# Gated cross-attention with an FFN decoded from a lookup table: a third score buffer, scores on two row halves of the array, DMA in place of TensorE transposes, FFN products on GpSimd

## The chip, the cores and the metric

One core of one Trainium2 chip. The metric is the device time of one execution in microseconds, median of three runs of the kernel before: 380.76 us (380.30 to 381.57).

## What is computed

1,024 rows of 256 features (4 x 256 tokens), attending to 1,024 context rows. Cut to what matters:

```python
def xattn(x, cond):                     # 16 heads of 16
    q = (x @ Wq + bq) / sqrt(16)        # per (row, head): round to 255 levels of its own largest value
    k, v = split(cond @ Wkv + bkv)      # k per (row, head), v per column over all rows
    attn = softmax(q @ k.T)             # 1024 x 1024 for each head, over ALL 1024 keys
    attn = fq_unsigned(attn)            # round to 255ths of the row's largest
    return (attn @ v) @ Wp + bp
def ffn(x):                             # 256 -> 688 -> 256; each weight is lut[index], 16 entries
    return (silu(x @ gate.T) * (x @ up.T)) @ down.T
x = x + tanh(g0) * xattn(layernorm(x), ctx)
x = x + tanh(g1) * ffn(layernorm(x))
```

## The kernel before, in words

The work on queries goes in 8 tiles of 128 rows (`t`), and in each over 16 heads (`h`); a pair is a **unit**, `u = 16 t + h`, 128 in all. Every engine has its own hand-written order: a loop over the units that does the unit's own step and then `beside(t, h)`, which issues the slower work of other tiles at fixed `h`.

**One unit.** TensorE multiplies one head's queries (128 rows of contraction: `keysT` holds the four fp16 parts of two heads, `queriesT` has zeros for the other head) with 1,024 keys, two matmuls of 512 columns into one of two score buffers `S` (L933). VectorE takes the row minimum of the negated scores, the bias (L697, `max_unit`). ScalarE exponentiates, rounds to 16-bit integers `probs` and sums (L438, `exp_unit`). The SyncE queue transposes `probs` by DMA into `probsT` (L262), and TensorE multiplies with `vint` four units later (L960, `times_v`, `LAG` = 4). `scores(u + 1)` waits until exp `u - 1` has freed its buffer; exp `u` waits until the transpose of `u - 4` has landed.

**Beside the units**, for tiles `t + 1`, `t - 1` and `t - 2`: project the queries (L877), quantise them (VectorE and GpSimd, `quantise_q`), transpose them on TensorE (L863) and copy them out (`store_even_qT` L430 on ScalarE, `store_odd_qT` L631 on VectorE); normalise the attention output, transpose (L943), project (L991), add the residual, normalise the row in 15 steps on VectorE (L744 to L748 are its Newton steps), transpose (L951); the FFN: gate and up products in six chunks (L1010), `tanh` on ScalarE (L471), two products on VectorE (L757, L760), `down` in three parts at h = 12, 13, 14 (L1022), result and store (L764, L255).

**Decoding the FFN weights.** Indices come in three matrices. For each: load `idx_sb`, convert on GpSimd (L290), write them to DRAM (`idx_dram`, 344 KB), read them back so that eight groups of 16 partitions hold the same 16 rows (`spread`, L239, eight DMAs of 16 partitions, 2.75 MB), compare on VectorE (`mark_places`, L667, two per piece) and sum with the table's entries on TensorE (`decode_weights`, L979, up to 60 matmuls of 16 columns per piece). 30 pieces, one per unit from unit 0; pieces 0 to 8 need matrix 0, 9 to 17 matrix 1, 18 to 29 matrix 2. The SyncE queue waits for the write of each matrix before it issues its spread; matrices 0 and 1 ahead of the unit loop, and the write of matrix 2 is waited for there too; the spread of matrix 2 follows the transpose of unit 8.

```python
for m in range(MATS):                               # L241 on, on SyncE
    sp.wait_ge(s["idx16_ready"], m + 1)
    ...
    sp.wait_ge(kept[m], 16)
    if m < 2:
        spread_indices(m)
```

**Ahead of the loop**, keys are projected in four blocks of two 128-row groups, quantised on VectorE, split into fp16 parts, transposed on TensorE (L852) and copied by ScalarE (L384); v likewise (L918, L489).

## Time and profile before

| | |
|---|---|
| median of 3 runs | 380.76 us |
| the profiled execution | 382.19 us, its span 380.4 us |
| mean granted TensorE clock | 0.812 of full |
| busy: PE, DVE, ACT, POOL | 288.9, 272.4, 198.4, 48.9 us |
| DMA packets' share of the 16 engines | 72.9% for the SyncE queue |

How to read it: busy times are shares of an average over four stages with different limits: preparation to 50.5 us (the first scores), decoding beside tiles 0 and 1 to 170.5 us (the exp of unit 32), steady tiles 2 to 7 to 355.1 us (the exp of unit 127), and the tail. A tile in the steady stretch takes 30.9 us. The granted clock has two levels, 1.2 GHz (shown as 0.5) and 2.4 GHz (1.0). PE is TensorE's matmuls, PEld its weight loads, DVE VectorE, ACT ScalarE, POOL GpSimd, SPq the SyncE queue.

### The profile page before, as it was taken

Reading aid. Unit: us, or ns where it says so; the run is one execution under the profiler, and the core shown is the slowest. Engines: PE = TensorE matmul, PEld = TensorE weight load, DVE = VectorE, ACT = ScalarE, POOL = GpSimd, SP = SyncE. Lnnn points to the kernel's source line nnn. Section 1 sums busy time; section 2 is a strip of 40 time slices with the busy share of each in tenths; the row PEclk is TensorE's granted clock in tenths of the full one; section 3 lists DMA queues with packets and bytes.
Section 4 is the critical chain, followed back from the end, with each engine's and each line's share of the span. In section 5 each row is a group of like instructions: output and inputs, shape, how many; then the busy total and the mean of one; then the engine's idle time right before and its main releaser. Section 6 shows DMA issues by size and latency. Waiting matters only on the chain.

```text
span 380.4 us, 9359 instructions
## 1 busy us (share of the span) xinstructions
PE 288.9 (76%) x3752; PEld 220.0 (58%) x3752; DVE 272.4 (72%) x627; ACT 198.4 (52%) x372; POOL 48.9 (13%) x83
## 2 busy tenths in 40 slices
PE   7766555449804999997888878788788778877887
PEld 7446534237603778755666656575476566565766
DVE  0799475428802878867698798879879879879463
ACT  1176412125501546466577576757757757757411
POOL 5121143006000003000300210030030030000000
PEclk9998756555655558758699699899989989989999
DMA  7779889979999946556669959766776856778700
GB/s 230 239 167 131 104 173 118 113 131 142 157 115 111 141 99 107 121 94 139 97 145 153 140 127 136 170 114 136 180 113 138 154 127 151 144 148 140 126 14 14
DMA packets 141930, 50.37 MB, mean 132 GB/s; under 512 B 136768, under 2 KB 140224, under 8 KB 141504
## 3 DMA queue, kind: packets, MB, share of 16 engines
q1 hardware_dynamic: 139936, 48.35, 72.9%
q10 hardware_dynamic: 1952, 1.44, 1.3%
q8 instruction: 29, 0.48, 0.6%
q14 instruction: 13, 0.11, 0.1%
HBM read 14.11 MB, written 2.11 MB: 43 GB/s over the span
## 4 chain that ended last, share of the span: by engine, by line
PE 39%; DMA 25%; DVE 17%; issue 13%; ACT 3%; SPq 2%; POOL 0%; DVEq 0%; ACTq 0%
DMA idx_dram<-idx 14%; PE S L933 10%; DVE vTint L697 10%; PE W L1010 8%; DMA probsT<-probs 8%; PE W L979 7%; PE W L991 4%; DMA idx_sb<-idx 3%; PE O L960 3%; PE W L1022 2%; ACT probs L438 2%; SPq L239 2%; PE W L877 2%; PE S L1010 1%; PE PT L951 1%
## 5 line engine op out<-in xcount | busy, mean ns | idle before, releaser
L438 ACT ACTIVATE probs<-S,ebias 128x1024 uint16<-128x1024 f32 x128 | 142.7, 1115 | 67.1 <-DVE vTint L697 52.4
L697 DVE TENSOR_SCALAR_CACHE_REDUCE vTint<-S 128x1024 f16<-128x1024 f32 x128 | 156.3, 1221 | 25.2 <-PE S L933 23.3
L933 PE MATMUL S<-keysT,queriesT 128*128 128x512 f16 x256 | 91.0, 442 | 30.7 <-ACT probs L438 24.4
L960 PEld LDWEIGHTS O<-vint,probsT 128*128 128x128 f16 x1024 | 46.3, 100 | 50.2 <-issue 17.7
L667 DVE TENSOR_SCALAR hot<-spread,group_sb 128x1280 bf16<-128x1280 bf16 (+3 forms) x60 | 30.8, 555 | 46.7 <-PE W L979 41.1
L979 PE MATMUL W<-pickers,hot 128*128 128x16 bf16 (+1 forms) x1608 | 48.9, 174 | 19.9 <-issue 18.8
L979 PEld LDWEIGHTS W<-pickers,hot 128*128 128x128 bf16 (+1 forms) x1608 | 47.1, 104 | 23.7 <-issue 21.2
L960 PE MATMUL O<-vint,probsT 128*128 128x16 f16 x1024 | 45.9, 172 | 16.5 <-DMA probsT<-probs 12.9
L933 PEld LDWEIGHTS S<-keysT,queriesT 128*128 128x128 f16 x256 | 17.3, 100 | 37.8 <-ACT probs L438 30.7
L321 POOL TENSOR_TENSOR zdiv<-z,zinv 128x256 f32<-128x256 f32 x7 | 4.4, 622 | 220.5 <-DVE zinv L649 220.5
L1010 PE MATMUL W<-yT,wg 128*128 128x128 f32 x160 | 29.5, 313 | 3.0 <-DVE hT L760 2.6
L1010 PEld LDWEIGHTS W<-yT,wg 128*128 128x128 f32 x160 | 26.1, 218 | 7.1 <-DVE hT L760 3.1
L1022 PE MATMUL W<-wd,hT 128*128 128x256 f32 x96 | 25.5, 393 | 3.8 <-DVE queriesT L631 3.2
L1010 PE MATMUL W<-yT,wu 128*128 128x128 f32 x160 | 26.6, 293 | 0.0
L438 ACT ACTIVATION_READ_ACCUMULATOR probs<-S,ebias 128x1 f32 x128 | 25.0, 196 | 0.0
L1010 PEld LDWEIGHTS W<-yT,wu 128*128 128x128 f32 x160 | 23.7, 213 | 0.0
L1022 PEld LDWEIGHTS W<-wd,hT 128*128 128x128 f32 x96 | 17.0, 189 | 7.7 <-DVE queriesT L631 3.6
L471 ACT ACTIVATE hT<-W 128x256 f32<-128x256 f32 x20 | 7.6, 381 | 21.6 <-PE W L1010 21.6
L991 PE MATMUL W<-wp_sb,oT 128*128 128x256 f32 x32 | 14.6, 603 | 0.0
L454 ACT COPY wu<-W 128x160 f32<-128x160 f32 (+1 forms) x9 | 2.6, 287 | 20.4 <-PE W L979 20.4
L454 ACT COPY wg<-W 128x160 f32<-128x160 f32 (+1 forms) x9 | 2.6, 287 | 19.3 <-PE W L979 18.7
L757 DVE SCALAR_TENSOR_TENSOR hT<-hT,W 128x256 f32<-128x256 f32 x20 | 8.2, 409 | 4.8 <-ACT hT L471 4.8
(122 smaller groups left out, 315.2 us busy)
## 6 DMA issues: line engine op xcount, KB each, us to landing
spread<-idx_dram SPq DMA_DIRECT2D x24, 344.0 KB, 14.4
idx_sb<-idx SPq DMA_DIRECT2D x3, 688.0 KB, 13.1
probsT<-probs SPq DMA_TRANSPOSE x128, 2.8
idx_dram<-idx SPq DMA_DIRECT2D x3, 344.0 KB, 22.8
ctxT_sb<-ctxT SPq DMA_DIRECT2D x2, 512.0 KB, 8.7
x_sb<-x SPq DMA_DIRECT2D x1, 1024.0 KB, 10.6
out<-x SPq DMA_DIRECT2D x8, 128.0 KB, 2.0
wkv_sb<-Wkv ACTq DMA_DIRECT2D x2, 256.0 KB, 6.9
```

Source lines behind the costliest of these rows:

```text
L239: sp.dma_start(spread[m % 2][v * IR:(v + 1) * IR, :], idx_dram[m, :, :]).then_inc(in_spread[m], 16)
L438: nc.scalar.activation(probs[u % NPB][:, :], S[u % 2][:, :], ACT.Exp, bias=ebias[u % 2][:, :], scale=-1.0, accum_out=psum_of_exp[t % 2][:, ...
L667: last = nc.vector.tensor_scalar(target, source, group_sb[:, v:v + 1], None, ALU.is_equal)
L697: nc.vector.tensor_scalar(unused[:, u % 2, :], S[u % 2][:, :], math.log(PMAX), None, ALU.add, ALU.min, accum_out=ebias[u % 2][:, :]).then_ ...
L757: nc.vector.scalar_tensor_tensor(h, h, 1.0, group_bank(p, g)[:, 0:FB * P], ALU.add, ALU.mult).then_inc(s["silu_step"], 1)
L877: last = nc.tensor.matmul(W[1][:, 0:C], xnT[:, n, k * P:(k + 1) * P], wq_sb[:, k, :], start=(k == 0), stop=(k == CC - 1))
L933: last = nc.tensor.matmul(S[u % 2][:, c * HALF:(c + 1) * HALF], queriesT[t % 2][:, h, :], keysT[:, h // 2, c * HALF:(c + 1) * HALF], start ...
L960: last = nc.tensor.matmul(O[:, h * D:(h + 1) * D], probsT[u % NB][:, i, :].bitcast(fp16), vint[:, i, h * D:(h + 1) * D], start=(i == 0), s ...
L979: last = nc.tensor.matmul(W[0][0:rows, col:col + IR], hot[i % HOTS][v][:, first:first + rows], pickers[:, v, e, :], start=(v == e == 0), s ...
L991: last = nc.tensor.matmul(W[1][:, 0:C], oT[:, k, :], wp_sb[:, k, :], start=(k == 0), stop=(k == CC - 1))
L1010: last = nc.tensor.matmul(group_bank(p, g)[:, half + j * P:half + (j + 1) * P], w[:, k, c * P:(c + 1) * P], yT[:, k, :], start=(k == 0), s ...
L1022: last = nc.tensor.matmul(W[1][:, 0:C], hT[:, c * P:(c + 1) * P], wd[:, c, :], start=(c == 0), stop=(c == FCH - 1))
```

## The change

The whole program is rewritten around the units; arithmetic on the data stays what it was, but for the order of some sums.

- **Buffers.** PSUM now holds three score buffers `S` and two banks `A` (attention output and the transposes of rows) and `B` (projections, FFN). Units 0 to 31 still use two score buffers, because `S[2]` holds the decoded sums; from unit 32 all three, and `scores(u + 2)` is issued in step `u`, after exp `u - 1`.
- **Scores on two halves.** `keysT` now holds keys 0 to 511 in partitions 0 to 63 and keys 512 to 1023 in 64 to 127 (one head each, four parts), and each of the two matmuls of a unit contracts over 64 rows. The queries are wanted in both halves: `qT` as transposed, and `qU`, a copy with halves swapped by two DMAs.
- **Transposes by DMA.** Keys (4 of 2,048 columns), v (2) and each tile's queries (1,024 columns) go through the SyncE queue. The TensorE transposes and ScalarE/VectorE copies of them are gone. In the loop: queries after unit 7 of a tile, swap after unit 9 (`QSEND`, `QSWAP`).
- **Spread.** One DMA in place of eight. Spread 0 now stands ahead of the last key transpose and both v transposes; matrices 1 and 2 are written and spread from inside the loop (after units 1, 2 and 9).
- **Decode.** One matmul of 48 columns in place of three of 16, one weight load each; ScalarE copies three partial sums out (128 x 480), GpSimd adds them (two operations per piece).
- **FFN.** ScalarE copies gate and up out of PSUM (128 x 512) and then takes the tanh; GpSimd does all three products (`gate_times_up`). `down` is one piece of work at h = 13.
- **Norms.** The Newton steps run on GpSimd (`normalise_x` for the input, 14 small operations twice; `newton`, 9 small ones and the row itself); ScalarE's square root is gone.
- **Biases** of queries and keys by one-row matmuls; `vscale` folded into `wp_sb`.

```diff
+        def score_buffer(u):
+            return S[u % 2] if u < TRIPLE else S[(u - TRIPLE + 2) % 3]
...
+            def spread_indices(m):
+                sp.wait_ge(kept[m], 16)
+                if m >= 2:
+                    sp.wait_ge(s["hot_ready"], len([q for q in PIECES if q[0] <= m - 2]))
+                sp.dma_start(spread[m % 2][:, :], idx_dram[m:m + 1, :, :].broadcast_to([VG, IR, IC])).then_inc(in_spread[m], 16)
-                for v in range(VG):
-                    sp.dma_start(spread[m % 2][v * IR:(v + 1) * IR, :], idx_dram[m, :, :]).then_inc(in_spread[m], 16)
...
+            transpose_keys(0)
+            keep_indices(0)
+            transpose_keys(1)
+            transpose_q(0)
+            transpose_keys(2)
+            swap_q(0)
+            spread_indices(0)
+            transpose_keys(3)
+            transpose_v(0)
+            transpose_v(1)
+            keep_indices(1)
...
+                for c in range(2):
+                    q = (qT, qU)[(c + e) % 2][t % 2]
+                    last = nc.tensor.matmul(score_buffer(u)[:, c * HALF:(c + 1) * HALF], q[c * R:(c + 1) * R, a, :],
+                                            keysT[c * R:(c + 1) * R, h, :], start=True, stop=True)
...
+                    for v in range(VP):
+                        last = nc.tensor.matmul(target, hot[i % HOTS][v][:, first:first + rows], pickers[:, v, :, :],
+                                                start=(v == 0), stop=(v == VP - 1))
...
+                gu = gate_and_up[n % 2]
+                nc.scalar.copy(gu[:, :, :].rearrange("p a b -> p (a b)"), bank).then_inc(s["gate_up_stored"], 1)
+                act.wait_ge(s["gate_up_stored"], n + 1)
+                nc.scalar.activation(hT[:, g * GU_W:(g + 1) * GU_W], gu[:, 0, :], ACT.Tanh, scale=0.5).then_inc(s["tanh_ready"], 1)
...
+            def gate_times_up(p, g):
...
+                pool.tensor_tensor(gu[:, 1, :], gu[:, 0, :], gu[:, 1, :], ALU.mult).then_inc(s["gated_ready"], 1)
+                pool.wait_ge(s["tanh_ready"], n + 1)
+                pool.tensor_scalar(h, h, 1.0, 1.0, ALU.add, ALU.mult).then_inc(s["gated_ready"], 1)
+                pool.wait_ge(s["gated_ready"], 2 * n + 2)
+                pool.tensor_tensor(h, h, gu[:, 1, :], ALU.mult).then_inc(s["h_ready"], 1)
```

The fixed places in a tile now (h of the unit): on TensorE the query projection of the next tile at 0, gate and up chunks at 2, 3, 5, 6, 10, 11, output transpose at 5, output projection at 8, `down` at 13, row transpose at 14. On ScalarE the queries' copy at 1, gate and up at 3, 6, 11, the output copy at 5, the row copy at 14. On VectorE the queries' scale at 2, the output's normalisation at 4, residual and statistics at 9 and 10, the result at 15. On GpSimd the quantisation at 3, 4, 5, the FFN products at 4, 7, 12 and Newton at 11.

**The SyncE queue from the first spread on.** Before (`probsT` and, in the change, `work` are both the transposed probabilities' buffers):

```order
L245 DMA idx_sb<-idx 128x1376
L246 DMA idx_dram<-idx 128x1376
L239 DMA spread<-idx_dram 16x11008 x8
L245 DMA idx_sb<-idx 128x1376
L246 DMA idx_dram<-idx 128x1376
L239 DMA spread<-idx_dram 16x11008 x8
L246 DMA idx_dram<-idx 128x1376
L262 DMA_TRANSPOSE probsT<-probs 128x8x128 x9
L239 DMA spread<-idx_dram 16x11008 x8
```

Now:

```order
L283 DMA spread<-idx_dram 128x1x11008
L251 DMA_TRANSPOSE keysT<-work 128x16x128
L256 DMA_TRANSPOSE vint<-vTint 128x8x128 x2
L274 DMA idx_dram<-idx 128x1376
L277 DMA idx_sb<-idx 128x1376
L306 DMA_TRANSPOSE work<-work 128x8x128 x2
L283 DMA spread<-idx_dram 128x1x11008
L306 DMA_TRANSPOSE work<-work 128x8x128
L274 DMA idx_dram<-idx 128x1376
L306 DMA_TRANSPOSE work<-work 128x8x128 x7
L283 DMA spread<-idx_dram 128x1x11008
```

One of three spreads stood behind a transpose before; now all three have transposes right behind them.

**TensorE at h = 12 to 14 of a steady tile.** Before:

```order
L933 MATMUL S<-keysT,queriesT 128x512 x2
L960 MATMUL O<-vint,probsT 128x16 x8
L1022 MATMUL W<-wd,hT 128x256 x2
L933 MATMUL S<-keysT,queriesT 128x512 x2
L1022 MATMUL W<-wd,hT 128x256 x2
L960 MATMUL O<-vint,probsT 128x16 x8
L933 MATMUL S<-keysT,queriesT 128x512 x2
L951 MATMUL PT<-ident,yn 128x128 x2
L1022 MATMUL W<-wd,hT 128x256 x2
```

Now:

```order
L896 MATMUL A<-vint,work 128x16 x8
L937 MATMUL B<-wd,hT 128x256 x6
L880 MATMUL S<-keysT,qT 128x512
L880 MATMUL S<-keysT,qU 128x512
L896 MATMUL A<-vint,work 128x16 x8
L902 MATMUL A<-ident,yn 128x128 x2
```

The three parts of `down` have become one, and it stands between the scores of two units and ahead of the row transpose that ScalarE copies in the next unit.

**ScalarE in a steady tile**, from the exp of h = 15 of the tile before to h = 7. Before:

```order
L438 ACTIVATE probs,psum_of_exp<-S,ebias 128x1024 x5
L471 ACTIVATE hT<-W 128x256
L438 ACTIVATE probs,psum_of_exp<-S,ebias 128x1024 x2
L460 ACTIVATE oT<-PT,vscale 128x128 x2
L438 ACTIVATE probs,psum_of_exp<-S,ebias 128x1024 x2
L471 ACTIVATE hT<-W 128x256
```

Now:

```order
L561 ACTIVATE work,psum_of_exp<-S,ebias 128x1024 x3
L535 ACTIVATE qz<-B 128x256
L561 ACTIVATE work,psum_of_exp<-S,ebias 128x1024 x2
L593 COPY gate_and_up<-B 128x512
L595 ACTIVATE hT<-gate_and_up 128x256
L561 ACTIVATE work,psum_of_exp<-S,ebias 128x1024 x2
L577 COPY oT<-A 128x256
L561 ACTIVATE work,psum_of_exp<-S,ebias 128x1024
L593 COPY gate_and_up<-B 128x512
L595 ACTIVATE hT<-gate_and_up 128x256
```

Each tanh has a copy ahead of it, the queries' copy stands in the unit after their projection, and the second copy of gate and up in the unit of its own chunk, as the first.

## Rows read from the trace of the kernel before

**Rows 1.** Sums by stage, 0.00 to 380.40 us; the first row names the columns.

```profile
core 0: us, PE busy (x) PEld busy (x) DVE busy (x) ACT busy (x) POOL busy (x), PEclk, DMA share, GB/s
0.00:15.00 15.00, 10.25 (x79) 8.83 (x80) 3.05 (x15) 1.28 (x1) 4.97 (x12) 1.00 0.83 272
...
50.50:78.60 28.10, 15.00 (x316) 10.60 (x316) 15.36 (x26) 5.99 (x13) 7.76 (x12) 0.56 0.87 114
...
98.80:121.60 22.80, 6.75 (x151) 5.00 (x148) 7.26 (x13) 3.56 (x8) 0.00 (x0) 0.57 0.96 115
121.60:170.50 48.90, 46.94 (x1002) 35.72 (x1003) 37.53 (x87) 27.31 (x59) 3.99 (x7) 0.60 0.69 112
234.80:265.70 30.90, 24.99 (x243) 18.70 (x242) 26.60 (x63) 21.37 (x40) 3.76 (x7) 0.94 0.72 146
356.70:380.40 23.70, 18.41 (x145) 16.07 (x144) 9.38 (x31) 3.31 (x9) 0.00 (x0) 1.00 0.21 39
```

**Rows 2.** The chain of waits: start us, us, what.

```profile
27.20 24.96 DMA idx_dram<-idx
55.79 22.80 DMA idx_dram<-idx
...
84.51 1.60 PE W L979 x60
...
87.18 1.60 PE W L979 x60
...
98.80 22.83 DMA probsT<-probs
...
375.12 2.61 PE W L1022 x12
```

**Rows 3.** DMA issues: KB each, median us from issue to landing.

```profile
spread<-idx_dram SPq DMA_DIRECT2D x24, 344.0 KB, 14.4
...
probsT<-probs SPq DMA_TRANSPOSE x128, 2.8
```

**Rows 4.** Timeline, units 5 to 7 of tile 4: start us, us, engine, line.

```profile
244.52 0.60 PE L933 MATMUL S<-keysT,queriesT 128*128 128x512 f16 x2 [1.08 <-ACT probs L438]
...
244.97 0.36 PE L960 MATMUL O<-vint,probsT 128*128 128x16 f16 x8
...
245.16 1.23 DVE L697 TENSOR_SCALAR_CACHE_REDUCE vTint<-S 128x1024 f16<-128x1024 f32 x1
245.18 2.05 PE L991 MATMUL W<-wp_sb,oT 128*128 128x256 f32 x4
...
249.07 0.61 PE L1010 MATMUL W<-yT,wg 128*128 128x128 f32 x4
```

**Rows 5.** Groups by line in 236.10 to 267.00 us: busy us, mean ns, idle.

```profile
L438 ACT ACTIVATE probs<-S,ebias 128x1024 uint16<-128x1024 f32 x17 | 18.9, 1114 | 6.6 <-DVE vTint L697 6.5
...
L438 ACT ACTIVATION_READ_ACCUMULATOR probs<-S,ebias 128x1 f32 x16 | 3.1, 195 | 0.0
```

**Rows 6.** Timeline while weights are decoded, 48 to 98 us.

```profile
48.74 1.01 DVE L667 TENSOR_SCALAR hot<-spread,group_sb 128x1280 bf16<-128x1280 bf16 x2 [5.59 <-DMA spread<-idx_dram]
...
91.46 1.56 DVE L667 TENSOR_SCALAR hot<-spread,group_sb 128x1280 bf16<-128x1280 bf16 x2
```

**Rows 7.** Groups by line over the whole span: busy us, mean ns.

```profile
L471 ACT ACTIVATE hT<-W 128x256 f32<-128x256 f32 x20 | 7.6, 381 | 21.6 <-PE W L1010 21.6
...
L321 POOL TENSOR_TENSOR zdiv<-z,zinv 128x256 f32<-128x256 f32 x7 | 4.4, 622 | 220.5 <-DVE zinv L649 220.5
...
L645 DVE TENSOR_REDUCE zmax<-z 128x16 f32<-128x256 f32 x8 | 3.3, 409 | 0.0
...
L384 ACT COPY keysT<-O 128x512 f32<-128x512 f32 x4 | 2.3, 587 | 0.3 <-PE O L852 0.3
...
L649 DVE RECIPROCAL zinv<-zscale 128x16 f32<-128x16 f32 x8 | 2.0, 248 | 0.0
...
L350 POOL TENSOR_SCALAR vscale<-vscale 128x2 f32<-128x2 f32 x1 | 0.4, 414 | 0.0
```

1232 lines of the change are left out of this document (606 added, 626 removed).

## The prediction

> **What bounds the kernel now.** I read the sums by stage first, then the chain of waits, the DMA issues and the timeline of one steady tile.
>
> The sums by stage [rows 1] show four regimes. TensorE is the busiest engine while weights are decoded beside tiles 0 and 1 (46.94 of 48.9 us at a granted clock of 0.60), yet for 28.1 + 22.8 us of that time it has little to do and the DMA engines are 0.87 and 0.96 busy at only 114 and 115 GB/s. The chain of waits [rows 2] names these stretches: the write of indices lands only after 24.96 and 22.80 us, and the transpose of `probs` issued at 98.80 takes 22.83 us, where 2.8 is usual [rows 3]. All three stand behind a spread of 8 x 344 KB = 2.75 MB. Ahead of the loop this costs the start of the transposes, inside it a standstill. Between the standstills a unit takes 87.18 - 84.51 = 2.67 us, all of it in TensorE's chain [rows 2].
>
> In the steady tile no engine is full: TensorE 25.0, VectorE 26.6, ScalarE 21.4 of 30.9 us [rows 1]. The limit is the round over two buffers: scores 0.60, minimum 1.23, exp 1.11 plus 0.1 of its sum's reading that is not covered, and about 0.15 between engines [rows 4, 5], 3.2 us for two units, so 1.6 us each or 25.6 a tile. The other 5.3 us are places where TensorE does a long piece between scores (the 2.05 us of the output projection, which shows the low clock) [rows 4].
>
> **The change, part by part.** Let D be the time of one spread with the transposes waiting behind it.
>
> *Spread.* The bytes, their source and their partitions stay; one DMA replaces eight. Below: the engines have moved 272 GB/s while 0.83 busy, 328 GB/s if full, 8.6 us for 2.82 MB with the overhead [rows 1]. Above: if only half the engines took part and each kept its present pace, 48 us. Nearest is the spread itself, about 24 us at 115 GB/s [rows 1, 2], and I take D = 24, since engines that are 0.96 busy at a third of their shown rate wait for something that they share, which splitting differently does not remove.
>
> *Preparation.* GpSimd becomes the path: 14 small operations (between 0.1 and 0.414 each, I take 0.25: 3.5 us), scaled keys in blocks of 512 columns at twice 0.62, the first queries' seven operations at up to 0.62 [rows 7], one index conversion. Started about 9.3 us, when the first x rows and their statistics are there, and waiting once for the queries' projection, it gives the third key block at 29.4 and the spread's issue at about 33.5 us (27 to 40). The last key block's transpose is queued behind: scores at 33.5 + 24 + 2.5 = 60.0 us, where they are at 50.5 now: **+9.5 us**.
>
> *Decoding.* Three matmuls of 16 columns become one of 48, so TensorE's 1.60 us per piece [rows 2] falls to about 0.8, and VectorE sets the pace: minimum 1.22 + 1.01 for two comparisons [rows 6], about 2.25, plus 0.2 where GpSimd's new additions run beside them (1.56 in place of 1.01 where it is busy [rows 6]): 2.45 us for 2.67 now. ScalarE (1.21 + about 0.58 [rows 7]) and TensorE are under that. But two standstills now lie in the loop. From the scores at S: exp 1 at S + 5.6 (five comparisons' pairs stand ahead), spread 1 issued at S + 8.3, the transpose of unit 2 landed at S + 34.5, exp 6 then; unit 9's transpose out at S + 44.6, the next landed at S + 70.7, exp 14 then; 14 units at 2.4 and four at 1.6: exp 32 at S + 110.3 = 170.3 us. It starts at 170.5 now (the stage's end in the sums). Decoding gives back what preparation loses: **sum of both 0 us**.
>
> *Steady tiles.* With a third buffer the round allows 3.2 / 3 = 1.07 us and ScalarE becomes the path. Its own work: 16 exps at 1.21 = 19.4 [rows 5]; three copies and tanhs at 0.59 + 0.1 + 0.38 = 3.2 [rows 7]; three copies of 256 columns at 0.38: 23.7 us. Its waits: at h = 3 and 6 it copies what TensorE began with the same unit (scores and product 0.45 in issue, a chunk 0.9 [rows 4], 0.27 of latency, so 1.65 to 1.8 against 1.21): 0.5 each. At h = 14 the row transpose stands behind `down` in one piece, 2.61 us [rows 2]: 0.04 + 0.45 + 2.6 + 0.9 against two exps of 1.21: 1.6. At h = 3 VectorE is late by the queries' scale, which now waits for ScalarE's copy (0.41 + 0.2 + 0.25 and two waits, 0.95 [rows 7]): 1.0. At h = 10 and 11 residual, statistics and three small steps, 1.9 us, exceed VectorE's lead of 0.7 by 1.1. With 0.3 for semaphores: 28.7. One stretch at the low clock per tile, as now (mean 0.94 [rows 1]), adds 0.6: **29.3 us for 30.9**. Work hidden: GpSimd's products and Newton steps (about 14 us of 29; if small operations took 0.41 each, h_ready would pass `down` by 1.5 us), and the SyncE queue, with 17 transposes at 1.36 from issue to issue plus swaps and a store, 24.5 us: 4 us of slack. From exp 32 to exp 127 it is six tiles less 2.4 us: 173.4 against 184.6, **-11.2 us**. The scores' halves are worth nothing here if they run together, and 0.2 us per unit of TensorE's slack if not. Bounds: without TensorE waits 26 us a tile (-20), with twice the waits 33 (+22).
>
> *Tail.* Last exp to end is 25.3 us now. The last group passes copy, tanh and GpSimd (0.59 + 0.38 + three at up to 0.62 [rows 7]) in place of tanh and two at 0.41: +1.4. The nine Newton operations on GpSimd queue behind three FFN groups: +2.8. Sum **+4.2 us** (1 to 8).
>
> 380.4 + 0 - 11.2 + 4.2 = 373.4 us of span. The profiled execution took 382.19 for its 380.4, and stands 1.4 above the median of the runs: 373.4 + 1.8 - 1.4 = **373.8 us**.
>
> **The Trainium skill on the spread.** The Trainium skill, page DMA: Bandwidth & Descriptors, section Rules for kernel authors, says that an outermost dimension under 16, such as a leading broadcast of 8 copies, keeps a DMA to at most that many engines; that speaks against this change. By it alone, each engine at its present pace, D would be 48. The Trainium skill, page SBUF — State Buffer, section Door 1: The DMA port swizzle, gives 16 neighbouring partitions four ports and an asymptote of about 109 GB/s for them; the 115 GB/s of rows 1 agree, and eight engines on starts 16 partitions apart would again share four ports by its table, which would leave D at 24.
>
> **Rivals.**
> - *A, the spread gets fast.* If the one DMA reaches partitions far apart at once, D falls. For: 328 GB/s when other transfers run. Against: nothing in the trace moves these rows fast. Each us of D counts three times until the cover of four units (9.8 us less 3) is reached: D = 13 gives -33, 341 us; D = 8.6 about 329.
> - *B, the spread gets slow* (ends slower). Place: all three spreads, since every transpose waits behind each. With half the engines and no common limit D = 48, +72 us, 446; at D = 32, +24, 398. It decides from D = 26.3, where 3 x 2.3 us eat the gain. Against: the common limit argued from the DMA rows [rows 1]; for it, one DMA is spread by its own shape, which no row shows. The Trainium skill, DMA: Bandwidth & Descriptors, Rules for kernel authors, is the rule that would bring it about.
> - *C, TensorE's clock falls in the steady tiles.* The halved scores thin its work; before 244.5 us it had idled, and the projection after it shows the low level [rows 4], as all decoding does [rows 1]. At the low level a chunk costs twice its 0.9 on ScalarE's path and `down` 5.2: 9 us a tile if always, so at a mean clock of 0.75 +4 a tile, 398 us. It decides from about 1.1 us a tile.
> - *D, the halves don't overlap* and the array stays occupied as now: TensorE is at 25 of 29 us, its waits on the path grow by 0.2 at five places: +6, 380 us, no change.
>
> **How the numbers follow.** Forecast 0.47, A 0.26, B 0.10, C 0.12, D 0.05. About 0.3% is what a measurement of this kernel can tell, 379.6 to 381.9. The forecast's own range is 362 to 386: preparation -6 to +6, steady -8 to +8, the tail -3 to +4; 0.13 of its 0.47 lies above 379.6. Faster: 0.34 + 0.26, and 0.10 from C and D with small prices: 0.70. Same 0.07, slower 0.23. The range 337 to 393 leaves out D under 11.5 us below, and B and the stronger half of C above.
>
> **What would show it.** Right: first scores near 60 us; the transposes of units 2 and 10 each landing some 24 us after issue, DMA near 115 GB/s meanwhile; exps 2.4 us apart in decoding and ScalarE's waits in a steady tile at h = 3, 6 and 14 on TensorE and h = 10 on VectorE; 29.3 us a tile; ScalarE busy about 24 of them. Wrong: a spread far from 24 us, a granted clock under 0.88 in tiles 2 to 7, ScalarE waiting mainly for the SyncE queue, or GpSimd's products ending after TensorE asks for them.

## The result and the profile after

The changed kernel takes **446.5 us** (median of 4 runs, 442.5 to 449.1) where the kernel before takes 381.2 on the same chip: a ratio of **1.170** (95% interval 1.160 to 1.180). The forecast was 373.8, with a range of 337 to 393. The profiled execution took 442.5 us, its span is 440.8. Several of the kernels below differ from run to run by 2 to 4% together with TensorE's granted clock; so medians are given for the times, with ratios to the kernel before as run on the same chip wherever the runs allow one, and the terms are read stage by stage in the profiled executions.

The stages, from the exps of units 0, 32 and 127 in each trace (the forecast's 62.4 is its 60.0 us for the first scores and the 2.4 us from there to the first exp as before):

| | before | forecast | after | after less forecast |
|---|---|---|---|---|
| first exp | 52.9 | 62.4 | 86.7 | +24.3 |
| exp 0 to exp 32 | 117.6 | 107.9 | 118.4 | +10.5 |
| exp 32 to exp 127 | 184.6 | 173.4 | 203.9 | +30.5 |
| exp 127 to the end | 25.3 | 29.5 | 31.8 | +2.3 |

Sums by stage of the changed kernel, with the columns of [rows 1]:

```profile
core 0: us, PE busy (x) PEld busy (x) DVE busy (x) ACT busy (x) POOL busy (x), PEclk, DMA share, GB/s
86.67:205.08 118.41, 56.38 (x846) 36.52 (x846) 72.58 (x139) 51.90 (x98) 52.21 (x93) 0.56 1.00 137
205.08:242.47 37.39, 30.27 (x234) 20.27 (x232) 22.16 (x45) 22.16 (x41) 12.79 (x26) 0.73 0.71 125
242.47:273.68 31.21, 24.70 (x234) 16.76 (x234) 22.03 (x45) 22.17 (x43) 12.79 (x26) 0.89 0.87 157
273.68:307.26 33.58, 26.45 (x234) 17.93 (x234) 22.02 (x45) 22.27 (x43) 12.78 (x26) 0.85 0.87 146
307.26:341.78 34.52, 26.42 (x234) 17.98 (x234) 22.08 (x45) 22.21 (x43) 12.80 (x26) 0.85 0.86 142
```

Rows two to five are tiles 2 to 5. ScalarE is busy 22.2 us and VectorE 22.0 of 31.2 to 37.4: the relief that the change was to bring is there (VectorE had 26.6 of 30.9 [rows 1]), and the tiles are longer all the same. The longest tile has the lowest PEclk, 0.73, and the shortest the highest, 0.89. A clock under 0.88 is a sign of being wrong that the forecast named; three of these four tiles show it.

**Preparation.** GpSimd, the SyncE queue and TensorE in the first 54 us (start us, us, what; in brackets the idle time before, and what ended it):

```profile
13.52 1.06 POOL L367 TENSOR_TENSOR zq<-marks,kscale 128x512 f32<-128x512 f32 x1 [0.67 <-DVE marks L665]
32.84 0.62 POOL L383 TENSOR_TENSOR qint<-qz,qinv 128x256 f32<-128x256 f32 x1 [18.26 <-DVE qinv L679]
```

```profile
37.76 1.83 SPq L251 DMA_TRANSPOSE keysT<-work  x1
...
53.17 0.65 SPq L283 DMA_DIRECT2D spread<-idx_dram  x1
53.87 28.57 SPq L251 DMA_TRANSPOSE keysT<-work  x1
```

```profile
16.02 0.44 PE L831 MATMUL S<-ident,xn 128*128 128x128 f32 x2 [1.73 <-ACT xn L512]
16.29 1.33 PE L813 MATMUL S<-wkv_sb,ctxT_sb 128*128 128x256 f32 x4
...
27.02 1.22 PE L815 MATMUL S<-bk_row,ones_row 1*128 1x256 f32 x2
28.16 2.08 PE L837 MATMUL B<-wq_sb,xnT 128*128 128x256 f32 x4
```

GpSimd stands for 18.26 us in the middle of its path, waiting for the scale of the first queries. VectorE can't give it, since the queries' projection on TensorE (28.16) stands behind key blocks 2 and 3, which run from 16.3 to 28.2, and the clock falls to the low level meanwhile: four matmuls of 256 columns took 1.13 us before the idle 1.73 us, and take 2.08 from 18.70 us on. The rest of GpSimd's path moves back with it; the first spread is issued at 53.17, 20 us behind the forecast, and the last key transpose stands behind it and lands 28.57 us after its own issue.

**The spreads.** By the packet records they run 54.6 to 82.1, 94.8 to 121.8 and 133.6 to 160.5: 27.5, 27.0 and 26.9 us, where eight DMAs took 23.7 to 24.1 before. A packet is one row of 22,016 bytes. Before, they came sixteen at a time and took 2.81 us each; now eight start together, at 54.59 to 54.66, and take 1.66 us on average, and the next eight start at 56.31. So eight engines seem to carry the one DMA, each row 1.7 times as fast as before. The Trainium skill, DMA: Bandwidth & Descriptors, Rules for kernel authors, says that a leading broadcast of 8 copies keeps a DMA to at most 8 engines; the trace, with eight rows at a time, agrees. That the time doesn't double would fit the Trainium skill, SBUF — State Buffer, Door 1: The DMA port swizzle, by whose table starts 16 partitions apart fall on four ports, an estimate of 109 GB/s; measured are 2.82 MB in 27.1 us, 104 GB/s. For 16 neighbouring partitions the page has the same 109, and there the measurement is higher: the eight DMAs of before moved 117 to 119 GB/s. That the ports were the limit is not shown by any run here.

**The steady tile.** Timeline of tile 4 at units 13 to 16:

```profile
299.36 0.39 PE L880 MATMUL S<-keysT,qU 64*128 64x512 f16 x1 [1.56 <-ACT work L561]
299.36 0.39 PE L880 MATMUL S<-keysT,qT 64*128 64x512 f16 x1
299.68 0.36 PE L896 MATMUL A<-vint,work 128*128 128x16 f16 x8
299.86 0.41 POOL L443 TENSOR_SCALAR hT<-hT 128x256 f32<-128x256 f32 x1
299.89 4.52 PE L937 MATMUL B<-wd,hT 128*128 128x256 f32 x12
300.35 0.72 POOL L445 TENSOR_TENSOR hT<-hT,gate_and_up 128x256 f32<-128x256 f32 x1
300.60 1.11 ACT L561 ACTIVATE work<-S,ebias 128x1024 uint16<-128x1024 f32 x1 [0.20 <-DMA work<-work]
304.35 0.39 PE L880 MATMUL S<-keysT,qT 64*128 64x512 f16 x1
304.35 0.39 PE L880 MATMUL S<-keysT,qU 64*128 64x512 f16 x1
304.46 0.48 DVE L750 SCALAR_TENSOR_TENSOR x_sb<-B,tg2h,x_sb 128x256 f32<-128x256 f32 x1 [5.20 <-PE B L937]
304.67 0.36 PE L896 MATMUL A<-vint,work 128*128 128x16 f16 x8
304.86 1.22 DVE L717 TENSOR_SCALAR_CACHE_REDUCE ctxT_sb<-S 128x1024 f16<-128x1024 f32 x1
304.89 0.42 PE L902 MATMUL A<-ident,yn 128*128 128x128 f32 x2
305.24 0.39 PE L880 MATMUL S<-keysT,qU 64*128 64x512 f16 x1
305.24 0.39 PE L880 MATMUL S<-keysT,qT 64*128 64x512 f16 x1
305.34 0.37 ACT L583 COPY yT<-A 128x256 f32<-128x256 f32 x1 [3.53 <-PE A L902]
306.00 1.22 DVE L717 TENSOR_SCALAR_CACHE_REDUCE ctxT_sb<-S 128x1024 f16<-128x1024 f32 x1
306.11 1.11 ACT L561 ACTIVATE work<-S,ebias 128x1024 uint16<-128x1024 f32 x1 [0.40 <-DVE ctxT_sb L717]
```

Read it from L937. `down` is one piece here, 4.52 us for the 2.61 of [rows 2], at the low level of the clock. TensorE stood idle for 1.56 us just ahead of it; but in tile 3 it stood idle for the same 1.56 us, and `down` took 2.84, so the idle time alone doesn't decide. While it runs, the scores of unit 15 lie finished in their buffer (written at 299.36), but VectorE's next instruction is `result` (L750), which waits for `down` for 5.20 us with the minimum of unit 15 behind it. ScalarE has the same: the copy of the transposed rows (L583) waits 3.53 us, with an exp behind it. From the exp at 300.60 to the next at 306.11 are 5.5 us, two to three exps' time; in tiles 2 to 7 this gap is 4.1 to 5.8 us. A like gap (3.4 to 4.2 us) stands behind exp 9, where VectorE's `residual` waits 3.11 us for the output projection.

A third gap, 4.4 to 4.6 us in every one of the six tiles, stands behind exp 6, and no edit of the order below was aimed at it:

```profile
285.32 1.20 PE L928 MATMUL B<-yT,wg 128*128 128x128 f32 x4
287.07 0.59 ACT L593 COPY gate_and_up<-B 128x512 f32<-128x512 f32 x1 [2.49 <-PE B L928]
288.01 1.10 ACT L561 ACTIVATE work<-S,ebias 128x1024 uint16<-128x1024 f32 x1
```

ScalarE's copy of gate and up waits 2.25 to 2.49 us for TensorE's chunk, which runs at the low level here (1.20 us for the 0.61 of [rows 4]), with the exp of unit 7 behind it. In those tiles of runs 3, 6 and 7 where the clock is at the high level there, the gap is 3.17 us.

The rows of units 13 to 16 show one forecast met and one term too large. The halves of the scores start together and both end after 0.39 us, where the two in sequence took 0.60 [rows 4]. And when nothing is in the way, exps follow each other every 1.09 us: the reading of the sum [rows 5] costs nothing, so my 1.21 per exp was too much, by 1.9 us a tile.

**The tail.** In the chain that ended last, GpSimd's groups and Newton steps stand one behind another (start us, us, what):

```profile
418.03 0.73 POOL gate_and_up L441
...
421.81 0.34 POOL nt L426
...
425.05 1.23 POOL yn L434
426.32 0.60 PE A L902 x2
```

### The profile page after: what moved, and what is told of

Read it like the earlier page. It is cut to its first block and busy times, and to the rows that moved or that the text cites. A ratio compares the mean times of both kernels' runs of the same rounds, so it can differ in the third digit from the quotient of the medians.

```text
span 440.8 us, 7107 instructions
## 1 busy us (share of the span) xinstructions
PE 282.7 (64%) x2548; PEld 188.5 (43%) x2548; DVE 230.4 (52%) x472; ACT 205.9 (47%) x381; POOL 164.2 (37%) x332
## 5 line engine op out<-in xcount | busy, mean ns | idle before, releaser
L561 ACT ACTIVATE work<-S,ebias 128x1024 uint16<-128x1024 f32 x128 | 141.9, 1110 | 119.7 <-DVE ctxT_sb L717 73.6
L717 DVE TENSOR_SCALAR_CACHE_REDUCE ctxT_sb<-S 128x1024 f16<-128x1024 f32 x128 | 152.3, 1218 | 52.2 <-PE S L880 52.0
L880 PE MATMUL S<-keysT,qT 64*128 64x512 f16 x128 | 61.0, 479 | 51.3 <-DMA keysT<-work 27.0
L880 PE MATMUL S<-keysT,qU 64*128 64x512 f16 x128 | 61.0, 480 | 30.4 <-ACT work L561 30.2
L896 PE MATMUL A<-vint,work 128*128 128x16 f16 x1024 | 46.5, 173 | 46.8 <-DMA work<-work 43.7
L896 PEld LDWEIGHTS A<-vint,work 128*128 128x128 f16 x1024 | 35.5, 100 | 86.0 <-DMA work<-work 46.0
L708 DVE TENSOR_SCALAR marks<-spread,group_sb 128x1280 bf16<-128x1280 bf16 (+3 forms) x60 | 33.9, 607 | 40.7 <-PE S L955 40.7
L937 PE MATMUL B<-wd,hT 128*128 128x256 f32 x96 | 31.6, 490 | 2.0 <-POOL hT L445 1.3
L928 PE MATMUL B<-yT,wg 128*128 128x128 f32 x144 | 31.2, 351 | 0.0
L383 POOL TENSOR_TENSOR qint<-qz,qinv 128x256 f32<-128x256 f32 x8 | 5.4, 677 | 62.4 <-DVE qinv L679 62.4
L750 DVE SCALAR_TENSOR_TENSOR x_sb<-B,tg2h,x_sb 128x256 f32<-128x256 f32 x8 | 3.9, 484 | 46.5 <-PE B L937 46.5
L928 PE MATMUL B<-yT,wu 128*128 128x128 f32 x144 | 26.7, 318 | 0.0
L937 PEld LDWEIGHTS B<-wd,hT 128*128 128x128 f32 x96 | 23.1, 250 | 7.9 <-POOL hT L445 2.6
L928 PEld LDWEIGHTS B<-yT,wu 128*128 128x128 f32 x144 | 24.1, 237 | 0.0
```

The lines of the kernel that those rows point to most:

```text
L383: pool.tensor_tensor(heads(qint[:, :]), heads(qz[:, :]), wide(qinv[:, :], H), ALU.mult).then_inc(s["quant_step"], 1)
L561: nc.scalar.activation(probs[u % NPB], score_buffer(u)[:, :], ACT.Exp, bias=ebias[u % 3][:, :], scale=-1.0, accum_out=psum_of_exp[t % 2][: ...
L708: last = nc.vector.tensor_scalar(target, source, group_sb[:, v:v + 1], None, ALU.is_equal)
L717: nc.vector.tensor_scalar(junk[:, u % 2, :], score_buffer(u)[:, :], math.log(PMAX), None, ALU.add, ALU.min, accum_out=ebias[u % 3][:, :]). ...
L880: last = nc.tensor.matmul(score_buffer(u)[:, c * HALF:(c + 1) * HALF], q[c * R:(c + 1) * R, a, :], keysT[c * R:(c + 1) * R, h, :], start=T ...
L896: last = nc.tensor.matmul(O[:, h * D:(h + 1) * D], probsT[u % NB][:, i, :].bitcast(fp16), vint[:, i, h * D:(h + 1) * D], start=(i == 0), s ...
```

## Experiments

Two theories at first. **O**: the loss against the forecast is the order of the engines' work (in preparation the queries' projection behind the keys, in a tile instructions that wait for a long piece with minima and exps behind them); the spread costs 3 us at each of three places. **S**, the forecast's rival B: the spread. **C** is the forecast's rival C, the clock. Every kernel of the list is the changed kernel with the edit shown, unless it says otherwise.

### 1. The spread in eight DMAs

```diff
-                sp.dma_start(spread[m % 2][:, :], idx_dram[m:m + 1, :, :].broadcast_to([VG, IR, IC])).then_inc(in_spread[m], 16)
+                for v in range(VG):
+                    sp.dma_start(spread[m % 2][v * IR:(v + 1) * IR, :], idx_dram[m, :, :]).then_inc(in_spread[m], 16)
```

> The changed kernel with each spread issued as eight DMAs of 16 partitions again, nothing else. Theory O (the loss against the forecast lies in the order of the engines' work; the spread is 27.1 us for 24.0 before and costs 3 us at each of three places): each spread takes 24 us again, the queue issues for some 4 us longer per spread, and the kernel gains 3 to 9 us, 438 to 444 us. Theory S (one DMA for three spreads is what makes the kernel slow, because only half of the engines carry it): 40 us or more come back, under 405 us.

437.9 us (430.6 to 443.4), ratio 1.127 (1.117 to 1.137). The spreads take 23.3, 25.8 and 25.2 us. The profiled execution is 7.9 us shorter than that of the changed kernel, within O's 3 to 9; by the ratios it would be 16 us, more than that. S falls: with the spreads of before, the kernel is still 12.7% slower than before.

### 2. The first queries ahead of key blocks 2 and 3

```diff
             project_k(1)
             transpose_xn(0, 1, S[2])
+            ...
+            project_q(0)
             project_k(2)
             project_k(3)
-            ...
-            project_q(0)
```

> The changed kernel with the projection of the first queries on TensorE ahead of key blocks 2 and 3 instead of behind them. Theory O: GpSimd stood idle for 18.3 us waiting for the first queries' scale, because TensorE's projection of them stood behind 15 us of key projections at a granted clock of 0.53. With the projection first GpSimd waits about 5 us, the first spread is issued near 40 us in place of 53.2, and the kernel gains 10 to 14 us: about 433. Rival P (the first spread waits for key blocks 2 and 3 or for the write of the indices all the same): the spread is issued at 50 us or later and the gain is under 4 us.

436.6 us, ratio 1.139 (1.131 to 1.147). GpSimd waits 7.17 us instead of 18.26, spread 0 is issued at 45.3 instead of 53.2, the first exp comes at 77.9 instead of 86.7. O holds, at 8 to 10 us in place of 10 to 14. But the wait at the queries was not the only one. With it shorter a second opens on GpSimd, and the spread is still issued 12 us behind the forecast:

```profile
38.03 1.11 ACT L529 ACTIVATE vT<-S,bv_sb 128x1024 f32<-128x1024 f32 x1 [9.64 <-PE S L821]
40.98 0.62 POOL L373 TENSOR_SCALAR work<-work 128x512 f16<-128x512 f16 x1 [9.82 <-DVE work L671]
```

ScalarE makes the parts of the third key block behind its copy of v (L529), for which it waits 9.64 us, and VectorE and then GpSimd wait for these parts. Run 15 takes this up.

### 3. Result and row transposes one unit later

```diff
-        ON, OTR, OST, OPROJ, RESID, NEWTON, YTR, YST = 4, 5, 5, 8, 9, 11, 14, 14
+        ON, OTR, OST, OPROJ, RESID, NEWTON, YTR, YST = 4, 5, 5, 8, 9, 11, 15, 15
-        DOWN, RES, STORE = 13, 14, 15
+        DOWN, RES, STORE = 13, 15, 15
```

(and a wait for `yT_stored` ahead of the tail's first `gate_up`).

> The changed kernel with the last residual on VectorE (result) and the row transposes with their copy on ScalarE (transpose_y, store_yT) at h = 15 instead of 14, one unit further behind the down product at h = 13. Theory O: in tiles 2 to 7 the minimum of unit 15 and the exp of unit 15 stand behind instructions that wait for down; with them one unit later about 2 of the 4.2 us gap behind exp 14 go, in six tiles: a gain of 8 to 14 us, about 436. Theory C (the steady tiles are long because TensorE's clock is granted at 0.85 in place of 0.94): the gap stays, since down takes as long; a gain under 3 us.

428.2 us, ratio 1.117 (1.109 to 1.125): more than expected. Exp 32 to 127 falls from 203.9 to 186.6 us; 4 us of it come back in the tail. Tile 4:

```profile
268.84:299.26 30.42, 23.55 (x236) 16.31 (x234) 22.16 (x45) 22.22 (x43) 12.78 (x26) 0.94 0.93 161
```

30.4 for 33.6 us, at a clock of 0.94 for 0.85, though `down` still takes 4.16 to 4.52 us in every tile. Order and clock aren't apart yet.

### 4. Two score buffers

```diff
-    TRIPLE = 2 * H
+    TRIPLE = NT * H + 2
```

> The changed kernel with two score buffers to the end (the third is used for decoding and in the tail alone). Theory O: the third buffer gives 1.09 us in place of 1.6 for the units that have no long TensorE piece, about eight per tile; without it a tile gains back 4 us of length: slower by 18 to 26 us, about 464. Rival N (the third buffer gives nothing because every tile is bound by TensorE's long pieces and the waits for them): within 5 us of 443 to 449.

444.0 us, ratio 1.157 (1.151 to 1.163), against 1.170 for the changed kernel. O was wrong here and N right: as built, the third buffer gives nothing that the times show. Units without a long piece go from 1.09 to 1.6 to 1.9 us, and the gaps behind the long pieces shrink by most of it; exp 32 to 127 takes 207.1 us for 203.9.

### 5. The copies made by the write to DRAM

```diff
-                sp.dma_start(idx_dram[m, :, :].rearrange("a b -> (a b)").rearrange("(p n) -> p n", p=P),
-                             idx16[:, :]).then_inc(kept[m], 16)
+                sp.dma_start(idx_dram[m, :, :, :].rearrange("v a b -> v (a b)").rearrange("v (p n) -> p v n", p=P),
+                             idx16[:, :].unsqueeze(1).broadcast_to([P, VG, F * C // P])).then_inc(kept[m], 16)
-                sp.dma_start(spread[m % 2][:, :], idx_dram[m:m + 1, :, :].broadcast_to([VG, IR, IC])).then_inc(in_spread[m], 16)
+                sp.dma_start(spread[m % 2][:, :], idx_dram[m, :, :, :].rearrange("v a b -> (v a) b")).then_inc(in_spread[m], 16)
```

> The changed kernel with the eight copies of the indices made by the write to DRAM (2.75 MB, from 128 partitions), so that a spread is a plain load of 128 rows of 22,016 bytes. Theory E (a spread is slow because the destinations that its engines write at one moment lie 16 partitions apart or side by side, and the copies' source is not the limit): the load takes 8 to 12 us instead of 27 and the write 8 to 12 instead of 4; of three standstills of some 20 us two thirds go, and the kernel gains 20 to 35 us, about 418. Rival M (the rate of 100 to 120 GB/s belongs to rows of 22,016 bytes from DRAM, whatever their destinations): the load takes 24 to 27 us again, the write comes on top, and the kernel is slower by 10 to 25 us.

409.5 us (397.7 to 414.2; the profiled execution is the 397.7), more than the 20 to 35 us that were expected. In the profiled execution the writes take 9.1, 9.0 and 8.6 us and the loads 8.6, 7.7 and 9.1:

```profile
58.20:66.80 8.60, 0.00 (x0) 0.00 (x0) 0.00 (x0) 0.00 (x0) 0.75 (x2) 0.50 1.04 343
```

2.82 MB in 8.6 us are 328 GB/s (343 with all else that moved) into the same 128 partitions, from rows of the same 22,016 bytes, for 104 with eight engines and 117 to 119 with sixteen on neighbouring partitions. M falls: the row's size is not the limit. E's forecast holds, but not its cause alone, since the edit changes two things: which partitions are written at one moment, and that each row of DRAM is read once instead of eight times. Which of them made the spread slow is not shown. The first exp comes 15.3 us earlier, and exp 0 to exp 32 falls from 118.4 to 93.4 us. The Trainium skill, SBUF — State Buffer, Door 1: The DMA port swizzle, says that partitions 0 to 127 cover all 16 ports; the run agrees. Its range isn't enough by itself: the changed kernel's spread was also one transfer over all 128 partitions, and moved 104 GB/s.

### 6. `down` in three, besides 3

```diff
-                if t >= 2 and h == DOWN:
-                    pe.wait_ge(s["gate_up_stored"], FG * (t - 1))
-                    down(t - 2)
+                if t >= 2 and DOWN - 1 <= h <= DOWN + 1:
+                    i = h - DOWN + 1
+                    if i == 0:
+                        pe.wait_ge(s["gate_up_stored"], FG * (t - 1))
+                    down(t - 2, (2 * i, 2 * i + 1))
```

> The run with the residual result and the row transposes at h = 15, and down besides in three pairs of chunks at h = 12, 13 and 14 instead of one piece at 13. Theory O (the piece of 4.3 to 4.5 us at the low granted clock is more than two exps can cover): the gap behind exp 15 of 3.6 to 4.7 us falls to about 2.2, spread over three places that partly hide: 1 to 2 us a tile, 6 to 12 in all, 416 to 422. Rival Q (each piece then adds its own wait and the sum stays): within 3 us of 428.

420.8 us, ratio 1.108 (1.099 to 1.116). Exp 32 to 127 is 180.7 us. Each part of four matmuls takes 1.11 to 1.13 us in all six tiles, the high level, so 3.3 us of `down` in place of 4.2 to 4.5 in one piece. One tile ran at full clock:

```profile
298.89:326.82 27.93, 22.13 (x230) 14.61 (x226) 22.07 (x45) 22.02 (x41) 12.73 (x26) 1.00 1.03 170
```

### 7. The first residual later, besides 6

```diff
-        ON, OTR, OST, OPROJ, RESID, NEWTON, YTR, YST = 4, 5, 5, 8, 9, 11, 15, 15
+        ON, OTR, OST, OPROJ, RESID, NEWTON, YTR, YST = 4, 5, 5, 8, 10, 12, 15, 15
```

> As the run with down in three, and VectorE's first residual and its statistics at h = 10 and 11 instead of 9 and 10, the Newton steps on GpSimd at h = 12 behind the third FFN product. Theory O: the gap of 3.2 to 4.3 us behind exp 9 (VectorE waits for the output projection with the minimum of unit 10 behind it) shrinks to about 2; another 6 to 9 us in six tiles. Rival Q: the gap only moves to exp 10 or 11, no gain over the run with down in three.

426.4 us (418.0 to 432.2; the profiled execution is the 418.0): not told apart from run 6 by time. In the profiled execution the gap behind exp 9 is gone (1.09 us), those behind exps 10 and 11 grow to 2.1 to 3.3 and 2.3 to 3.5 (from 1.65 and 2.26), the stretch falls from 180.7 to 175.6 and the tail grows from 32.4 to 35.6.

### 8. Index conversion and spread first, besides 2

```diff
+            keep_indices(0)
+            spread_indices(0)
             transpose_keys(0)
-            keep_indices(0)
             transpose_keys(1)
             transpose_q(0)
             transpose_keys(2)
             swap_q(0)
-            spread_indices(0)
```

(and `indices_to_16_bits(0)` first on GpSimd).

> The changed kernel with the projection of the first queries ahead of key blocks 2 and 3, and the first index conversion first on GpSimd, its write and the first spread first in the SyncE queue, ahead of the transposes of keys. Theory O (in preparation the spread blocks the last transposes because it is issued at 53 us): spread 0 runs from about 14 to 41 us beside TensorE's projections, nothing waits for it, and the first exp comes near 60 us in place of 86.7: 22 to 28 us faster, about 420. Rival P: the inputs and the key transposes are delayed by as much as the spread takes, and under 10 us are gained.

422.7 us, ratio 1.100 (1.089 to 1.111). Spread 0 runs from 20.8 to 46.8 and the first exp comes at 62.3 us for 86.7. O holds: 24 us of preparation were order, above all that the last transposes stood behind the spread. The second wait of run 2 is still there (10.32 us).

### 9. All of them

> The changed kernel with all the edits that gained: first queries ahead on TensorE, index conversion, write and spread 0 first, copies made by the write to DRAM, down in three, result and row transposes at h = 15, residual at h = 10. Theory O (the parts of the loss are separate and add up): first exp at about 60 us, exp 32 some 94 us later, 29.5 us a tile, 35 us of tail: about 362 us. Rival R (they overlap: what one frees the next wait takes): 380 us or more.

**367.4 us, ratio 0.968 (0.959 to 0.976)**, 5 us above the expectation, and the first version of the new kernel that is faster than before. First exp at 58.3, exp 32 after 93.6 us more, 177.4 to exp 127, 36.6 of tail. The parts very nearly add up: the steady stretch is 2.8 us above the 174.6 that 29.5 us a tile would give, and the tail 1.6 above its 35.

### 10 and 11. TensorE's idle lumps filled

```diff
                 beside(u)
+                if t >= 2 and h in (7, 11, 12):
+                    keep_warm(AT, 12)
```

> The changed kernel, and in tiles 2 to 7 twelve matmuls of 128 columns without use on TensorE at the end of steps 7, 11 and 12, where it stands idle for 1.0 to 1.6 us ahead of the output projection and of down. Theory C (TensorE's clock falls because the third buffer and the halves leave it idle in one lump just before its long pieces, and this costs 2 to 3 us a tile): down takes 2.8 us in place of 4.5, the projection 1.1 in place of 2.05, the granted clock of a tile is 0.94 or more in place of 0.85, tiles of 31 in place of 33.6: 12 to 18 us faster, about 432. Theory O alone (the order of the engines makes the tiles long, the clock comes with it): the fillers lift the clock but the tiles shorten by under 1 us, 440 to 447.

434.1 us, ratio 1.145 (1.136 to 1.155). In all six filled tiles `down` takes 2.84 us (4.34 to 4.52 in five of six in the changed kernel) and the output projection 1.11 (1.33 to 2.05). Tiles 3 to 5:

```profile
240.28:271.37 31.09, 25.43 (x270) 18.18 (x270) 22.11 (x45) 22.27 (x42) 12.79 (x26) 0.95 0.93 157
271.37:304.92 33.55, 28.05 (x270) 19.71 (x270) 22.25 (x45) 22.27 (x42) 12.80 (x26) 0.85 0.78 146
304.92:336.01 31.09, 25.44 (x270) 18.16 (x270) 22.11 (x45) 22.27 (x42) 12.79 (x26) 0.95 0.91 158
```

C holds, with the order unchanged: the same tile takes 31.1 us at 0.95 and 33.6 at 0.85, and exp 32 to 127 falls from 203.9 to 192.3. In the middle tile `down` and the projection are fast and one more low stretch lies at h = 3, where nothing was filled. The gap behind exp 6 stays at 4.5 to 4.6 us in all of tiles 2 to 5. On top of run 9:

> All the edits that gained, and the fillers. Theory C: another 4 to 10 us over the run with all parts, and its repeated runs lie within 2 us of each other. Otherwise within 2 us of that run.

369.2 us, ratio 0.973 (0.964 to 0.982): no gain over 0.968. C as put for this run was wrong, and the two traces show why: with `down` in three its parts took 1.11 to 1.13 us each in all six tiles of run 9 already, so the fillers had only the projection left to quicken (1.11 us in all six tiles, for 1.11 to 2.05), and behind exp 9 nothing waited for it any more (1.09 us in both). The chunk ahead of exp 7 still runs low in all but one of run 11's tiles; where the idle time of this order lies wasn't filled.

### 12. The kernel before, with copies in DRAM

The edit of run 5 on the kernel before, in place of its eight DMAs.

> The kernel before the change with only the spreads altered: eight copies of the indices made by the write to DRAM, and each spread one load of 128 rows. Theory E: each write takes 10 us in place of 4, each spread 9 in place of 24, so the three standstills shrink by 9 to 15 us each: 25 to 40 us faster than the kernel before, ratio about 0.92. Rival M2 (its key transposes on TensorE and the decoding of 2.67 us a unit hide the spreads anyway): ratio above 0.97.

**356.3 us, ratio 0.940 (0.931 to 0.948)**. The first exp comes at 47.7 for 52.9, exp 0 to exp 32 takes 95.5 us for 117.6. 24 us, a little under the expected 25 to 40; the steady tiles are what they were. The standstills of [rows 1, 2] were worth that much, and an edit of a few lines removes them.

### 13. Run 9 with two score buffers

The edit of run 4 on run 9.

> The run with all parts, but with two score buffers to the end. Theory B (the third buffer pays once the waits behind long pieces are short): about seven units a tile go from 1.09 back to 1.6 to 1.8 us, 2.5 to 4 us a tile: 380 to 390 us. Rival N (a tile is bound by the sum of the long pieces, as it was in the changed kernel): within 4 us of 367.

376.0 us, ratio 0.981 (0.972 to 0.989); exp 32 to 127 takes 187.3 us for 177.4. The run's theory B (of the third buffer, not the forecast's rival) holds in its direction: with the waits shorter the third buffer gives 10 us there, 1.7 a tile, less than the expected 2.5 to 4. The tail is 2.0 us shorter with two, and by the ratios, 0.981 for 0.968, 5 us are left.

### 14 and 15. Tail on VectorE; keys ahead of v

Run 14 is run 9 with the last two tiles' FFN products and the last Newton steps on VectorE, as in the kernel before.

> The run with all parts, with the FFN products of the last two tiles and the last Newton steps on VectorE instead of GpSimd. Theory T (the tail is longer than before by what GpSimd takes longer and by its queue): last exp to end falls from 36.6 us to 29 to 31, about 361. Rival K (the tail follows TensorE's clock and its waits for scores to end): under 2 us.

366.4 us, ratio 0.957 (0.951 to 0.963); tail 33.9 us for 36.6, where T had 29 to 31. Inconclusive: the medians differ by 1 us, the ratios by 4 with intervals that overlap, and the same tail takes 35.9 in run 15 at a clock of 0.86. Run 15 moves ScalarE's key parts, VectorE's and GpSimd's last key steps ahead of v and of the second scaling of x:

```diff
             first_part(1)
-            store_vT(0)
             first_part(2)
-            store_vT(1)
             first_part(3)
+            store_vT(0)
+            store_vT(1)
```

> As the run with the tail on VectorE, and in preparation ScalarE makes the parts of keys 2 and 3 ahead of its copies of v, VectorE the second part of keys 3 ahead of the statistics of x, and GpSimd its last key step ahead of the second scaling of x. Theory P2 (GpSimd's wait of 10.7 us for the third key block is the copy of v in ScalarE's order): the last key transpose is issued at 38 to 42 us in place of 51, the first exp at 51 to 54 in place of 58: 4 to 7 us faster than the run with the tail alone. Rival V (v and the second scaling of x then end as late as the keys did): under 2 us.

362.9 us, ratio 0.947 (0.941 to 0.954). The last key transpose is issued at 41.4 us for 50.2 in run 14, the first exp comes at 54.7 for 57.4. P2's cause is right, but now v (transposed from 49.7) is nearly as late: 3 us in place of 4 to 7.

### 16. Run 9 with three loads per block

```diff
-                    for v in range(VP):
-                        last = nc.tensor.matmul(target, hot[i % HOTS][v][:, first:first + rows], pickers[:, v, :, :],
-                                                start=(v == 0), stop=(v == VP - 1))
+                    for e in range(3):
+                        for v in range(VP):
+                            last = nc.tensor.matmul(target[:, e, :], hot[i % HOTS][v][:, first:first + rows], pickers[:, v, e, :],
+                                                    start=(v == 0), stop=(v == VP - 1))
```

> The run with all parts, with three matmuls of 16 columns for each comparison's block again instead of one of 48 (each its own weight load). Theory L (VectorE sets the pace of decoding, TensorE's saving shows in part): TensorE's piece goes from 0.9 to 1.6 us and a unit from 2.41 to about 2.65 us, 4 to 6 us over 20 units: about 372. Rival F (TensorE sets the pace after all): a unit of 3.1 us or more, 380 and above.

379.2 us, ratio 0.984 (0.975 to 0.994). Sums from exp 0 to exp 32, of run 16 and of run 9:

```profile
57.38:158.04 100.66, 80.96 (x1918) 61.82 (x1918) 73.97 (x140) 52.06 (x98) 50.75 (x93) 0.52 0.98 210
```

```profile
58.25:151.87 93.62, 57.35 (x846) 36.76 (x846) 73.13 (x140) 52.06 (x98) 50.69 (x93) 0.58 0.97 227
```

Between exps 14 and 31 a unit takes 2.68 us for 2.42. Theory L in its direction, at 0.26 us a unit: shared loads take 24 us off TensorE and 7 off the stage. By the ratios to the kernel before on each chip, 0.984 for 0.968, the whole difference is 6 us, though the medians differ by 12. The clock in this stage was 0.52 in run 16's profiled execution for 0.58 in run 9's, so a part of the 7 us may be the clock's.

### 17 and 18. The kernel before, filled

```diff
                     if not first:
                         beside(t, h)
+                    if t >= 2 and h == 5:
+                        pe.wait_ge(s["q_step"], 4 * min(t + 1, NT - 1) + 1)
+                        pe.wait_ge(s["res_ready"], t - 2)
+                        keep_warm(W[1], 12)
```

> The kernel before with the twelve matmuls alone. Theory C: tiles of 30.8 become about 29, a ratio to the kernel before of 0.970 to 0.978. Rival H: a ratio of 0.995 or more.

372.3 us, ratio 0.977 (0.972 to 0.983), within the 0.970 to 0.978 that theory C said; exp 32 to 127 falls from 184.6 to 174.6 us. Rival H falls.

> The kernel before with copies made by the write to DRAM (e12), and twelve matmuls of 128 columns without use at the end of step 5 in tiles 2 to 7, where TensorE idles 1.08 us ahead of the scores and the output projection. Theory C (an idle lump just ahead of a long piece brings the low clock, and costs what the piece is longer): the projection takes 1.1 us in place of 2.05, the gap behind exp 7 falls from 4.2 to 4.9 us to about 2.5, tiles of 31.6 become 29.3: 8 to 11 us under e12, about 346. Rival H (the clock follows the busy share of the whole tile): the projection stays at 2.05 in most tiles, under 2 us.

**345.8 us, ratio 0.909 (0.901 to 0.916)**, the fastest version here, and what theory C said. Its tiles 3 and 4:

```profile
176.65:205.86 29.21, 23.99 (x255) 17.87 (x254) 26.36 (x63) 21.33 (x39) 3.74 (x7) 1.00 0.79 149
205.86:235.07 29.21, 23.99 (x255) 17.88 (x254) 26.37 (x63) 21.33 (x39) 3.74 (x7) 1.00 0.84 150
```

29.2 us for 30.9 [rows 1], on the old order with two buffers, by 0.83 us of matmuls whose results nobody reads. The output projection takes 1.11 us in five of six filled tiles, for 2.05 [rows 4]; the gap behind exp 7 is 2.47 us for about 4.1.

## Why the prediction was wrong

**Preparation, +24.3 us.** The step that failed is "GpSimd becomes the path ... waiting once for the queries' projection ... gives the spread's issue at about 33.5 us (27 to 40)". I priced GpSimd's operations (the small ones took 0.19 us each for my 0.25, the larger ones about what I said) and not the wait, which is set in TensorE's order: 18.3 us behind two key blocks at the low clock. With that order changed (run 2) 8.8 of the 24 us go. The "once" was wrong too: a second wait of 9.8 us, for the third key block's parts behind ScalarE's copy of v, then takes the first one's place. With the spread first (run 8) all 24 go.

**Decoding, +10.5.** The spread's D was 27.1 for 24, three times in the sum, twice here: 6 us by that arithmetic. Run 1, whose two spreads here are 2.9 us shorter together, takes 1.1 us off this stage, and 4.3 off preparation. Of the other 4 us, 2.5 lie behind exp 14: to exp 32 I had 39.6 us and it took 42.1; the rest stays unassigned. TensorE's piece and the pace were sized well: 2.42 us a unit where I had 2.45 (run 9).

**Steady tiles, +30.5.** The step that failed is "At h = 14 the row transpose stands behind `down` in one piece, 2.61 us ... 1.6", and the "0.6" for the clock. `down` took 4.3 to 4.5 us in five of six tiles, and I followed only ScalarE's queue: VectorE's `result` stands one unit behind `down`, with a minimum behind it; and behind exp 9 I had 1.1 us for VectorE's own work and no wait for the projection at all. The third is the "0.5" for ScalarE's wait at h = 6: it was 2.25 to 2.49 us in every tile, some 11 us over the six, as the chunk ran at the low level. Run 10 gives 11.6 us of the 30.5 to the clock with the order unchanged, run 3 gives 17.3 to the order of h = 14 with what the clock gained by it; runs 6 and 7 bring the stretch to 180.7 and 175.6, where the forecast had 173.4. The shares overlap and can't be added. That run 7 comes near my 29.3 us a tile is in part luck: its exps cost 1.09 us for my 1.21, 1.9 us a tile less, and waits that I had too small, that behind exp 6 among them, make up for it.

**Tail, +2.3.** The tail is 6.5 us longer than before for the forecast's 4.2, within the 1 to 8 given. The chain shows two groups right ahead of Newton and Newton with its row taking 4.5 us; moving both to VectorE gained between 1 and 4 us, no more than the repeated runs differ.

**The rivals.** B's number, 446, is the measured one, by chance: its D of 48 was 27.1. That is over the 26.3 from which B decides, but worth 9 us by its own count and not 72. The rate stayed near the common one that I had argued from [rows 1], with, it seems, half the engines. C, at 0.12, was real: a clock of 0.85 for 0.94 and 2.5 us a tile. D fell, the halves overlap. I gave four rivals and none was that an instruction waits at the head of a queue for a piece that another engine has yet to start, which is what cost most of what the runs assign, in two stages. The range failed since the preparation's (6 us either way) held no such wait, and since the bound of 33 us for a tile, at +22, was not in the range: the steady stretch's own was 8 us either way, it missed by 30, and all four terms went the same way.

## What to carry to other kernels

For each instruction that waits on another engine, write down what stands behind it in its own queue and what the producer has ahead of it in its own: a wait is priced on the producer's order, at the clock that it will then have. A faster inner loop can show as idle time in one lump ahead of TensorE's long pieces, and here most of these then ran at half speed; moving what waits for them one unit later (run 3), cutting them (run 6) and filling the lump (runs 10, 17 and 18) each gained, though filling added nothing on top of the other two, where `down` had the high level already (run 11). A DMA that repeats few rows over many partitions was quicker in two steps, where the first writes the copies and the second loads 128 rows at once.
